# Cross-attention and mixture of experts on 8 cores: second scores from masked queries, the last group mixed part by part, tail reordered

**Trace summary.** How to read it: one execution, slowest core, us unless ns; L and a number is a source line. 1 busy time by engine, 2 the same in 40 slices (tenths; PEclk the granted TensorE clock), 3 DMA queues, 4 the chain that set the end, 5 groups by cost and what they waited for, 6 DMA issues and landing times.

```text
span 69.3 us, 3160 instructions; the slowest of 8 cores (67.5 to 69.3 us)
## 1 busy us (share of the span) xinstructions
PE 56.5 (82%) x1391; PEld 40.2 (58%) x1391; DVE 42.2 (61%) x127; ACT 26.3 (38%) x62; POOL 21.9 (32%) x47
## 2 busy tenths in 40 slices
PE   3999999992999969999985999939947789959510
PEld 1363448661668657768753758727735778839400
DVE  1489249970478997849990749991615974130450
ACT  3542254570791502950601960230970053513000
POOL 5877960000059998076000050000050004170000
PEclk9999999999999999999999999999999999999997
DMA  0958970000000000000000000000000000012022
GB/s 2 213 111 143 297 273 24 0 9 0 0 9 0 9 0 14 0 9 0 9 0 0 5 9 0 9 0 9 0 9 0 0 0 0 9 63 88 0 72 79
DMA packets 2319, 2.56 MB, mean 37 GB/s; under 512 B 257, under 2 KB 2050, under 8 KB 2306
## 3 DMA queue, kind: packets, MB, share of 16 engines
q1 hardware_dynamic: 2162, 2.23, 11.4%
q10 hardware_dynamic: 144, 0.13, 1.1%
HBM read 1.84 MB, written 0.52 MB: 34 GB/s over the span
## 4 chain that ended last, share of the span: by engine, by line
PE 72%; issue 11%; DVE 6%; ACT 6%; DVEq 0%; ACTq 0%
PE ps_s L759 9%; PE ps_s L770 7%; PE ps_s L739 7%; PE ps_o L796 5%; PE ps_x L668 5%; PE ps_o L790 4%; PE ps_s L867 4%; PE ps_y L703 4%; ACT wT L398 3%; PE ps_s L668 3%; PE ps_z L691 3%; PE ps_y L835 3%; PE ps_z L748 2%; PE ps_x L682 2%; PE ps_x L714 2%
## 5 line engine op out<-in xcount | busy, mean ns | idle before, releaser
L398 ACT ACTIVATE wT<-ps_s 128x1024 f32<-128x1024 f32 x8 | 7.8, 1021 | 11.6 <-PE ps_s L770 11.6
L528 DVE TENSOR_REDUCE s_top<-ps_s 128x8 f32<-128x512 f32 x16 | 9.9, 682 | 3.4 <-PE ps_s L739 3.4
L288 POOL TENSOR_TENSOR rstd<-var_eps,minus_half 128x2 f32<-128x2 f32 x4 | 2.8, 700 | 25.2 <-DVE var_eps L487 25.2
L759 PE MATMUL ps_s<-qT,km 32*64 32x64 f32 x512 | 6.8, 231 | 1.7 <-issue 1.7
L770 PE MATMUL ps_s<-topT,spread 32*64 32x256 f32 x128 | 5.6, 389 | 2.5 <-issue 2.5
L759 PEld LDWEIGHTS ps_s<-qT,km 32*64 32x64 f32 x512 | 6.0, 130 | 2.6 <-issue 2.6
L273 POOL TENSOR_TENSOR rstd<-var_eps,minus_half 128x2 f32<-128x2 f32 x4 | 3.0, 747 | 10.6 <-DVE var_eps L487 10.6
L520 DVE TENSOR_SCALAR qT<-ps_z,qk_bias 128x256 f32<-128x256 f32 x4 | 1.9, 483 | 6.9 <-PE ps_z L691 6.9
L796 PEld LDWEIGHTS ps_o<-wT,vb 128*32 128x32 f32 x256 | 4.9, 110 | 1.4
L278 POOL TENSOR_SCALAR xn<-xt,mean_var,rstd 128x128 f32<-128x128 f32 x6 | 5.2, 873 | 0.4 <-POOL rstd L273 0.2
L796 PE MATMUL ps_o<-wT,vb 128*32 128x64 f32 x256 | 5.2, 219 | 0.0
(11 more groups left out here) (137 smaller groups left out, 107.0 us busy)
## 6 DMA issues: line engine op xcount, KB each, us to landing
xt<-x_dram SPq DMA_DIRECT2D x4, 128.0 KB, 4.3
cT<-ctxT_dram SPq DMA_DIRECT2D x4, 128.0 KB, 5.4
out_dram<-res SPq DMA_DIRECT2D x4, 128.0 KB, 1.8
a_in<-a_dram SPq DMA_DIRECT2D x1, 256.0 KB, 5.1
bwT<-bwT_dram SPq DMA_DIRECT2D x1, 256.0 KB, 5.5
w_rest<-w_rest_dram SPq DMA_DIRECT2D x1, 132.5 KB, 5.2
w_qk<-w_qk_dram ACTq DMA_DIRECT2D x1, 129.0 KB, 3.1
rows<-rows_dram SPq DMA_DIRECT2D x1, 0.5 KB
```

The lines of the kernel that those rows point to most:

```text
L398: nc.scalar.activation(wT[p % 2][:, :, a, :], ps_s[:].rearrange("p (g a q) -> p g a q", a=GROUP_PAIRS, q=PART_TOK)[:, :, a, :], ACT.Exp, s ...
L528: nc.vector.tensor_reduce(s_top[p % 2][:, :, g, 0:GROUP_HEADS], s_bank(g).rearrange("p (t j k) -> p t j k", t=PART_TILES, k=SEQ), AX_X, AL ...
L759: mm(ps_s[SEQ * j2:SEQ * j2 + SEQ, col:col + SEQ], km[p % 2][rows_of, b, 2 * a + j2, :], qT[p % 2][rows_of, SEQ * b:SEQ * b + SEQ], start= ...
```

**Starting point.**

| what | value |
|---|---|
| time, median of 3 runs | 71.86 us (71.61 to 71.96) |
| the profiled execution: its own time, its span | 71.06 us, 69.3 us |
| TensorE matmul, weight load busy | 56.5 us (82%), 40.2 us (58%) |
| VectorE, ScalarE, GpSimd busy | 42.2 us (61%), 26.3 us (38%), 21.9 us (32%) |
| chain that ended last | PE 72%, issue 11%, DVE 6%, ACT 6% |
| second scores, L759, 32x64 f32 | 512 records, mean 231 ns |
| ScalarE copy of 128x256 f32 to SBUF, L340 | mean 384 ns |
| granted TensorE clock, mean of the slowest core | 0.994 |

**Computes.**

```python
def attention(x, ctx):                      # x, ctx: (128, 64, 128)
    q, k, v = heads(LN(x) @ Wq + bq), heads(ctx @ Wk + bk), heads(ctx @ Wv + bv)
    attn = softmax(q @ k.T / sqrt(8))       # the local mask covers all 64 x 64
    return merge(attn @ v) @ Wo + bo
x = x + tanh(g_xattn) * attention(x, ctx)
h = LN(x)
gates = softmax of the two largest of (h[:, 0, :] @ Wr.T), 0 elsewhere
mid = einsum('blh,erh->belr', h, A)
expert_out = einsum('belr,ehr->belh', mid, Bw)
x = x + tanh(g_ffn) * einsum('be,belh->blh', gates, expert_out)
```

**Patch.**

- `key_scores` now takes the plain keys as the stationary operand and masked queries `qm` as the moving one: two heads lie side by side in the columns, so it has 32 matmuls of 128 columns in each part where it had 64 of 64 columns. ScalarE writes `qm` in four operations a part (`mask_queries`). The first scores still use `km`. `kT` gets a second buffer.
- In the last part `values(3)` and its four copies move ahead of the exp, and the second half of the expert products moves behind `less_maxima`.
- The second group of batches is mixed in two parts of four batches (`mix_part`, 16 matmuls of 64 columns each) where it was mixed in two halves of the output columns (4 matmuls of 128 columns each).
- The outputs (`centred_out`, `experts_out`) go by part, the first mix starts ahead of `last_attention_out(0)`, `tangent(1)` stands ahead of `scale_result`, and some PSUM areas change place.

```diff
@@ -124,8 +124,9 @@
...
         xnT = sb("xnT", [D, PART_TOK])
-        kT = sb("kT", [P, PART_TOK])
+        kT = each(sb, "kT", 2, [P, PART_TOK])
         qT = each(sb, "qT", 2, [P, PART_TOK])
+        qm = sb("qm", [P, PART_B, 2, GROUP_PAIRS, SEQ])
         km = each(sb, "km", 2, [P, PART_B, GROUP_HEADS, SEQ])
...
@@ -159,7 +160,7 @@
...
         def v_bank(p):
-            return ps_z if p == LAST else ps_x
+            return ps_y if p == LAST else ps_x
 
...
@@ -168,14 +169,15 @@
...
         def last_y(t):
-            return (ps_z, ps_o)[t][:, 0:D]
+            return (s_bank(2), ps_o)[t][:, 0:D]
 
...
         def den_area(p):
-            return ps_y[:, 0:PART_TOK] if p == LAST else ps_o[:, PART_TOK:2 * PART_TOK]
-
-        mix_banks = ((s_bank(0), s_bank(1)), (s_bank(2), ps_y[:]))
-        y2_areas = (s_bank(3)[:, 0:PART_TOK], s_bank(3)[:, PART_TOK:2 * PART_TOK], ps_o[:, 0:PART_TOK], s_bank(0)[:, 0:PART_TOK])
+            return ps_z[:, 0:PART_TOK] if p == LAST else ps_o[:, PART_TOK:2 * PART_TOK]
+
+
+        mix_banks = (s_bank(0), s_bank(1), s_bank(2), ps_y[:])
+        y2_areas = tuple(bank[:, 0:PART_TOK] for bank in (s_bank(3), s_bank(1), ps_o, s_bank(0)))
 
...
@@ -193,7 +195,7 @@
...
         xnT_filled, xnT_taken = sem("xnT_filled"), sem("xnT_taken")
-        q_filled, q_taken = sem("q_filled"), sem("q_taken")
+        q_filled, q_taken, q_masked = sem("q_filled"), sem("q_taken"), sem("q_masked")
         k_filled, k_taken, k_masked = sem("k_filled"), sem("k_taken"), sem("k_masked")
...
@@ -208,8 +210,8 @@
...
         wmix_filled = each(sem, "wmix_filled", 4)
-        wmix_taken = each(sem, "wmix_taken", len(MOE))
-        y2_filled, scaled = sem("y2_filled"), sem("scaled")
+        wmix_taken = each(sem, "wmix_taken", 4)
+        y2_filled, scaled = each(sem, "y2_filled", PARTS), sem("scaled")
         out_ready, out_done = each(sem, "out_ready", PARTS), sem("out_done")
...
@@ -225,11 +227,12 @@
...
 
-        def wmix_half(n, half):
-            return wmix[:, CB * n:CB * n + CB, 64 * half:64 * half + 64].rearrange("p b (c h) -> p c b h", h=16)
-
-        def mixed(n, half):
-            return mix_banks[n][half].rearrange("p (c b h) -> p c b h", b=CB, h=16)
+        def wmix_of(m):
+            return wmix[:, 0:CB, 64 * m:64 * m + 64] if m < 2 else wmix[:, PART_B * m:PART_B * m + PART_B, :]
+
+        def copy_of_mix(m):
+            nb = CB if m < 2 else PART_B
+            return (wmix_of(m).rearrange("p b (c h) -> p c b h", h=16), mix_banks[m].rearrange("p (c b h) -> p c b h", b=nb, h=16))
 
...
@@ -346,9 +349,10 @@
...
                     act.wait_ge(bias_taken, 1)
-                else:
-                    act.wait_ge(k_masked, GROUP_HEADS * p)
-                nc.scalar.activation(kT[:], ps_y[:, 0:PART_TOK], ACT.Identity, bias=qk_bias[:, 1:2]).then_inc(k_taken, 1)
+                if p >= 2:
+                    act.wait_ge(k_masked, GROUP_HEADS * (p - 1))
+                    act.wait_ge(st_filled, p - 1)
+                nc.scalar.activation(kT[p % 2][:], ps_y[:, 0:PART_TOK], ACT.Identity, bias=qk_bias[:, 1:2]).then_inc(k_taken, 1)
 
...
@@ -372,6 +376,18 @@
...
                     nc.scalar.activation(a_c[:, e4, :], a_in[:, e4, :], ACT.Identity, bias=a_mean[:, e4:e4 + 1]).then_inc(a_ready, 1)
+
+            def mask_queries(p):
+
+                act.wait_ge(q_taken, p + 1)
+                act.wait_ge(masks_ready, 1)
+                if p >= 1:
+                    act.wait_ge(st_filled, p)
+                for j2 in range(2):
+                    for a in range(GROUP_PAIRS):
+                        j = 2 * a + j2
+                        nc.scalar.activation(qm[:, :, j2, a, :], qT[p % 2][:].rearrange("p (b q) -> p b q", b=PART_B), ACT.Copy,
+                                             scale=head_mask[:, j:j + 1]).then_inc(q_masked, 1)
 
...
@@ -412,12 +428,13 @@
...
 
-            def take_mix(n, half):
-                act.wait_ge(wmix_filled[2 * n + half], 1)
-                copy(wmix_half(n, half), mixed(n, half), wmix_taken[n])
+            def take_mix(m):
+                act.wait_ge(wmix_filled[m], 1)
+                dst, src = copy_of_mix(m)
+                copy(dst, src, wmix_taken[m])
 
             def scale_result(p):
-                act.wait_ge(y2_filled, 1)
+                act.wait_ge(y2_filled[p], 1)
                 act.wait_ge(rstd2_ready, p + 1)
...
@@ -432,6 +449,7 @@
...
             take_keys(1)
+            mask_queries(0)
             tanh_gates()
...
@@ -440,23 +458,27 @@
...
             for p in range(1, PARTS):
+                mask_queries(p)
                 if p < LAST:
...
                 if p == LAST:
-                    take_expert_products(1)
+                    take_values(p)
                     tangent(0)
                 exp(p)
-                take_values(p)
+                if p < LAST:
+                    take_values(p)
+                else:
+                    take_expert_products(1)
                 take_x1T(p - 1)
-            take_mix(0, 0)
+            take_mix(0)
+            take_mix(1)
             take_x1T(LAST)
-            take_mix(0, 1)
+            tangent(1)
             for p in MOE[0]:
                 scale_result(p)
-            tangent(1)
-            take_mix(1, 0)
+            take_mix(3)
 
...
@@ -509,7 +531,7 @@
...
                 for j in range(GROUP_HEADS):
-                    nc.vector.tensor_scalar(km[p % 2][:, :, j, :], kT[:].rearrange("p (b k) -> p b k", b=PART_B), head_mask[:, j:j + 1], None, ALU.mult).then_inc(k_masked, 1)
+                    nc.vector.tensor_scalar(km[p % 2][:, :, j, :], kT[p % 2][:].rearrange("p (b k) -> p b k", b=PART_B), head_mask[:, j:j + 1], None, ALU.mult).then_inc(k_masked, 1)
 
...
@@ -607,12 +629,13 @@
...
 
-            def take_mix(n, half):
-                dve.wait_ge(wmix_filled[2 * n + half], 1)
-                nc.vector.tensor_copy(wmix_half(n, half), mixed(n, half)).then_inc(wmix_taken[n], 1)
+            def take_mix(m):
+                dve.wait_ge(wmix_filled[m], 1)
+                dst, src = copy_of_mix(m)
+                nc.vector.tensor_copy(dst, src).then_inc(wmix_taken[m], 1)
 
             def result(p):
-                dve.wait_ge(y2_filled, p)
+                dve.wait_ge(y2_filled[p], 1)
                 dve.wait_ge(rstd2_ready, p + 1)
...
@@ -655,7 +678,7 @@
...
             own_gates(1)
-            take_mix(1, 1)
+            take_mix(2)
             for p in MOE[1]:
...
@@ -706,7 +729,7 @@
...
                 if p == LAST:
-                    pe.wait_ge(topT_taken, PARTS)
+                    pe.wait_ge(x1T_taken, 2)
                 else:
...
@@ -750,14 +773,13 @@
...
 
-                for a in range(GROUP_PAIRS):
-                    for b in range(PART_B):
-                        for j2 in range(2):
-                            for g in range(GROUPS):
-                                rows_of = slice(GROUP_ROWS * g, GROUP_ROWS * g + GROUP_ROWS)
-                                col = 512 * g + PART_TOK * a + SEQ * b
-                                mm(ps_s[SEQ * j2:SEQ * j2 + SEQ, col:col + SEQ], km[p % 2][rows_of, b, 2 * a + j2, :],
-                                   qT[p % 2][rows_of, SEQ * b:SEQ * b + SEQ], start=a == 0 and b == 0, stop=False)
+                pe.wait_ge(q_masked, GROUP_HEADS * (p + 1))
+                for b in range(PART_B):
+                    for j2 in range(2):
+                        for g in range(GROUPS):
+                            rows_of = slice(GROUP_ROWS * g, GROUP_ROWS * g + GROUP_ROWS)
+                            mm(s_bank(g)[SEQ * j2:SEQ * j2 + SEQ, :].rearrange("p (a q) -> p a q", a=GROUP_PAIRS)[:, :, SEQ * b:SEQ * b + SEQ],
+                               kT[p % 2][rows_of, SEQ * b:SEQ * b + SEQ], qm[rows_of, b, j2, :, :], start=b == 0, stop=False)
 
...
@@ -782,7 +804,7 @@
...
                 if apart:
-                    pe.wait_ge(mix_ready, 2)
+                    pe.wait_ge(topT_taken, PARTS)
                 for a in range(GROUP_PAIRS):
...
@@ -808,7 +830,7 @@
...
                 if t == 0:
-                    pe.wait_ge(v_taken, 4 * PARTS)
+                    pe.wait_ge(weights_ready, GROUP_PAIRS * PARTS)
                 mm(last_y(t), oT[:, P * t:P * t + P], wo_g[:], start=True, stop=True).then_inc(y_filled, 1)
...
@@ -829,7 +851,7 @@
...
                 else:
-                    pe.wait_ge(x1T_taken, 2)
+                    pe.wait_ge(v_taken, 4 * PARTS)
                 for hc in range(4):
...
@@ -841,7 +863,7 @@
...
                 else:
-                    pe.wait_ge(x1_ready, PARTS)
+                    pe.wait_ge(rden_ready, PARTS + 1)
                 mm(route[n][0:CB, 0:EXPERTS], x1T[:, CB * SEQ * n:CB * SEQ * (n + 1):SEQ], wr_c[:], start=True, stop=True).then_inc(logit_filled, 1)
...
@@ -856,43 +878,50 @@
...
 
-            def mix_experts(n, half):
-                pe.wait_ge(gmix_ready, n + 1)
+            def mix_experts(half):
+
+                pe.wait_ge(gmix_ready, 1)
```

(119 more changed lines are left out.)

**Estimate beforehand.** The prediction took TensorE to bound the four attention parts. Second scores 2.0, stalls 2.7, early values 0.8 and tail 1.3 us summed to 6.8 us saved, from 71.86 to 65.1 us, range 62.9 to 67.6.

**After the run.**

| | before | after |
|---|---|---|
| time, median | 71.79 us (71.61 to 71.96) | 62.40 us (61.89 to 62.65) |
| span of the slowest core | 69.3 us | 60.8 us |
| TensorE matmul busy, records | 56.5 us, 1391 | 54.3 us, 1183 |
| VectorE, ScalarE busy | 42.2 us, 26.3 us | 42.3 us, 32.5 us |
| chain that ended last | PE 72%, issue 11%, DVE 6%, ACT 6% | PE 57%, DVE 19%, ACT 9%, DMA 6%, issue 4% |

Some executions of a kernel are slower as a whole, with the cores of one die at a lower granted clock, and every ratio here is of the fast ones alone.

What follows compares the result with a forecast made beforehand.

Steps and rivals of the forecast that it cites:

- What bounds the kernel: Four attention parts: TensorE bounds them, busy 9.46 of 10.64 us in the third, in a loop from first scores to exp.
- The stalls called issue: TensorE's chain after the dense second-score burst: stalls of 1.46, 1.03 and 1.14 us mostly go, 2.7 of 3.6 us saved.
- The second scores' own time: Second scores in each part: 64 records of 128 columns take 1.1 us, about 0.5 us saved a part, 2.0 us.
- floor of about 8.5 us a period: Period of each attention part: VectorE keeps all its work, so none falls below about 8.5 us.
- The masks on ScalarE: Each part: four added operations near 384 ns, 1.5 us a part, while ScalarE waits for the row maxima.
- The early values of the last part: Last part, between exp and times_v: the values, 0.89 us on ScalarE, leave the chain, 0.8 us saved.
- The tail: After the attention parts: tangent(1) no longer behind 1.14 us of result scaling, first_deviations(1) earlier; 1.3 us saved.
- the part-by-part mix: In the tail: more, smaller matmuls, counted against the gains there; no separate size given.

**Why the prediction was wrong in its size.**

The main cause of the 9.4 us is that TensorE has fewer, longer instructions in the second scores: 64 matmul records of 128 columns in each part where there were 128 of 64. With these alone put into the kernel before, the time fell from 71.7 to 65.7 us. Most of that was no work of the engine, but stalls at which it ran out of instructions: on the slowest core 5.4 us between record starts before, none after. With each new matmul cut into two of 64 columns in the changed kernel, by the same masks, buffers and waits, the stalls came back and the time rose from 62.4 to 69.4 us. Not all of these 7.0 us are the count's: a part without a stall took 2.9 us there, 0.4 more than the old second scores, and why is not shown (the two halves follow each other on the same rows of the engine, which the old order avoids).

- **What bounds the kernel** (TensorE in the four parts, in the loop of first scores, maxima, second scores, subtraction of the maxima, exp): right. Shortening the second scores shortened the period, from 10.64 to 8.32 us in the third part.
- **The stalls called issue** (forecast: they follow the instruction burst, and 2.7 of 3.6 us go): the way was right, and the size is the step that failed. The forecast took three entries of the chain, left out a fourth of 0.56 us, and let a quarter of the rest stay. The slowest core had four, 1.46, 0.56, 1.03 and 1.14 us. The engine started no record for 1.83, 0.78, 1.40 and 1.36 us there, 5.4 us in all, since an issue entry begins only when the records in flight have ended. All of it went, twice the forecast term: the changed kernel has no such gap on any core. That the stalls belong to instruction numbers was shown: they come 256 records or a multiple of that apart, 2.3 to 2.7 us after a packet of the instruction queue starts, and with 98 instructions put ahead of all work they kept their numbers and moved 98 records through the work.
- **The second scores' own time** (forecast 0.5 us saved in each part, 2.0 in all): the size held, but partly by luck. From the second scores to the end of the maxima's subtraction a part without a stall took 2.48 us with the old ones (with 98 instructions put ahead of the kernel before, its first part has no stall) and 2.01 us with the new ones: 0.47 us a part, 1.9 in all. But the forecast had priced a record of 64 columns at 17 ns, as it took the 87 pieces that the chain counts in 1.46 us for the number of records. All 128 pass in that time, 11 ns each; by 17 ns the old ones would have taken 2.2 us, and the saving against the 1.1 us that it gave the new ones would have been 1.1 us a part, not the 0.5 that it wrote down.
- **Given back**: 5.4 and 1.9 are 7.3 us, and with the new second scores alone the periods shortened by 6.8 us in the trace. The rest went to the next limit: in the second part VectorE's maxima (2.48 us), reciprocals (1.68), masks and queries are the chain, and the period fell only from 9.53 to 8.83 us. The time fell by 6.0 us; the slowest core there began its first scores at 11.01 us, where that of the kernel before began at 9.19. The forecast's floor of about 8.5 us a period nearly held: 8.3 to 9.0.
- **The masks on ScalarE** (forecast 1.5 us a part, hidden): 1.7 us a part for four, hidden in all parts but the first, where they stand on the chain beside the loads' late arrival. Right but for that part.
- **The early values of the last part** (forecast 0.8 us): 1.2 us by the medians, 0.56 us by the traces, so 0.8 is neither refuted nor confirmed.
- **The tail** (forecast 1.3 us): too small. With the old tail the time was 64.5 against 62.4 us, 2.1 us, and in the trace the way from the last attention product to the last result fell from 14.01 to 11.06 us. Of these 2.95 us, 2.4 come from the order (the last group's routing is no longer behind all eight first products and 1.14 us of scaling): with the new order and the mix in halves the way took 11.62 us. The forecast charged the part-by-part mix as a cost; it gave the last 0.56 us, so it was a gain.

The sum was therefore short in three terms: 4.7 us forecast for the second scores and their stalls against 6.0 us, 0.8 against 1.2 for the values, 1.3 against 2.1 for the tail. The range allowed no more than 9 us of gain.

**What to carry to other kernels.**

Count TensorE's instructions as well as its columns: where many float32 matmuls of 64 columns run together, try two side by side on the moving side, even if another, idle engine has to write 1.7 us of masked copies for it. Issue entries in the chain within a dense burst, at record numbers that are multiples of 256 apart, point to a dry instruction supply; here they went when the burst got shorter, and cutting the matmuls again brought them back with every wait unchanged. Size such a stall from the starts of the records on both sides (5.4 us here), not from the issue entries (4.2 us), and price a record from the number that runs in a stretch (128 in 1.45 us), not from the xN of the chain (87). In this tail, a mix cut by who consumes it (parts) beat one cut by output columns by 0.55 us, since products and results of the first part then start under the second.

**What the runs showed of the hardware that I had not expected.**

- At the thirty gaps on the eight cores of the kernel before, TensorE went on 2.2 to 2.8 us after the start of the latest 16.4 kB packet of its instructions. The second scores, 256 instructions (128 weight loads, 128 matmuls), are through in 1.45 us, so an edge in them or behind them cost 0.6 to 1.5 us on the chain. At the four gaps of the slowest core the packet had started 0.6 to 1.2 us after the edge before was passed: in the four kernels whose edges I timed, 256 instructions never passed in less than 2.7 us. 98 more instructions at the start moved the edges and took one stall of four away; the one time measured there was 70.31 beside 71.70 us.
- A pair of weight load and matmul record of 64 columns in a 32x64 tile takes 11 ns (128 in 1.45 us), one of 128 columns 17.5 ns (64 in 1.12 us), one of 256 columns 28 ns (32 in 0.89 us). Twice the columns cost 1.5 to 1.6 times as much, so the same columns in half the records took 0.33 us less a part.
- The same 64-column records took 14 ns each when two on the same rows of the engine followed each other (128 started in 1.83 us, in the changed kernel with its matmuls cut in two). Whether that is the reason no run shows.
